# Four fused vision blocks: where ACT loads the table set of Gelu in the second and fourth pass

## The edit

In the hidden-layer part of ACT's step, an explicit load of the table set `gelu_and_others` is put after the copies of the values (and, in the fourth pass, of Y) and ahead of the two waits that come before the first Gelu. Nothing else is edited.

```diff
             @block.scalar
             def _(act):
                 LOG_EXP = "natural_log_exp_and_others"
+                GELU = "gelu_and_others"
...
                     if st.m:
+                        act.preload_act_table_set(GELU)
 
                         st.wait("hd_parts_2", 4)
                         for j in (0, 1):
```

## The computation

```python
def block(x, ...):                       # L1 (second pass) and L3 (fourth pass)
    h = layernorm(x)                     # over 96 channels
    h = windows(roll(h, -3))             # 7 x 7 windows, 49 tokens each
    q, k, v = split(h @ w_qkv + b_qkv)   # 6 heads of 16
    attn = softmax(q @ k.T * scale)      # Exp
    x = x + unroll(attn @ v @ w_proj + b_proj)
    h2 = layernorm(x)                    # rsqrt
    mlp = gelu(h2 @ w_fc1 + b_fc1)       # hidden width 384, exact Gelu
    return x + mlp @ w_fc2 + b_fc2
```

## Where the time went without the edit

| what | before |
|---|---|
| time, median of three | 11,433.82 us |
| the profiled execution's own time | 11,434.82 us |
| its span in the profile | 11,433.0 us |
| TensorE matmuls busy | 10,873.7 us (95%) |
| TensorE weight loads busy | 8,530.3 us (75%) |
| ACT busy | 7,647.9 us (67%) |
| DVE busy | 7,310.2 us (64%) |
| GpSimd busy | 5,844.1 us (51%) |
| table loads of ACT at L1277 | 512, 656.9 us busy, idle before them 603.7 us |
| table loads of ACT at L1284 | 512, 656.9 us busy, idle before them 9.0 us |

### One profiled run, no edit

How to read it: one execution, slowest core, us unless ns; L and a number is a source line. 1 busy time by engine, 2 the same in 40 slices (tenths; PEclk the granted TensorE clock), 3 DMA queues, 4 the chain that set the end, 5 groups by cost and what they waited for, 6 DMA issues and landing times. The chain is left out here.

```text
span 11433.0 us, 395055 instructions
## 1 busy us (share of the span) xinstructions
PE 10873.7 (95%) x160084; PEld 8530.3 (75%) x160084; DVE 7310.2 (64%) x12431; ACT 7647.9 (67%) x13429; POOL 5844.1 (51%) x7492
## 2 busy tenths in 40 slices
PE   6999998999999999999899999998999999999999
PEld 4666666777777777777677777776878778877877
DVE  4555555777777777763476767675666666666665
ACT  4555555777777777763376767675777777777776
POOL 2333334777777777760054444443555555555554
PEclk9999998999999999999999999998999999999999
DMA  2111111222222222226533333331110111011110
GB/s 60 50 46 50 49 40 38 52 51 52 52 51 52 51 51 52 52 49 212 179 81 77 79 77 79 77 80 29 24 25 24 24 25 24 24 25 24 25 24 21
DMA packets 1105566, 617.50 MB, mean 54 GB/s; under 512 B 864636, under 2 KB 1076551, under 8 KB 1099689
## 3 DMA queue, kind: packets, MB, share of 16 engines
q1 hardware_dynamic: 1091368, 552.46, 20.2%
q10 hardware_dynamic: 12288, 38.54, 1.0%
HBM read 307.18 MB, written 282.75 MB: 52 GB/s over the span
## 5 line engine op out<-in xcount | busy, mean ns | idle before, releaser
L1499 POOL TENSOR_TENSOR L_HdL<-L_Hd,L_HdH 128x392 fp32r<-128x392 f32 x1536 | 1573.0, 1024 | 280.8 <-POOL L_HdH L1497 280.1
L1006 PE MATMUL banks<-L_ident,L_PR 113*113 113x113 f32 x9216 | 1201.3, 267 | 1.2 <-DVE L_X L1405 0.7
L1006 PEld LDWEIGHTS banks<-L_ident,L_PR 113*113 113x113 f32 x9216 | 1142.9, 180 | 64.1 <-DVE L_X L1405 9.8
L1497 POOL CAST L_HdH<-L_Hd 128x392 fp32r<-128x392 f32 x1536 | 786.0, 512 | 737.7 <-issue 681.9
L1234 ACT COPY L_PT<-banks 113x452 f32<-113x452 f32 x1792 | 885.9, 538 | 398.7 <-PE banks L1006 398.2
L1250 ACT ACTIVATE L_PR<-L_SX 113x588 f32<-113x588 f32 x1536 | 1087.9, 708 | 51.7 <-DVE L_SX L1377 10.3
L1069 PE MATMUL banks<-L_VB,L_PT 113*49 113x34 f32 x36864 | 1064.0, 213 | 1.4 <-ACT L_PT L1234 1.0
L1277 ACT ACT_TABLE_LOAD x512 | 656.9, 1283 | 603.7 <-PE banks L1013 603.6
L1371 DVE TENSOR_REDUCE L_MX<-banks 113x12 f32<-113x588 f32 x1024 | 783.6, 765 | 432.0 <-PE banks L1052 432.0
L1488 POOL CAST L_XNH<-L_XN 97x392 fp32r<-97x392 f32 x512 | 448.5, 876 | 1159.9 <-DVE L_XN L1418 1159.9
L1069 PEld LDWEIGHTS banks<-L_VB,L_PT 113*49 113x49 f32 x36864 | 1015.9, 126 | 24.9 <-issue 1.5
(11 more groups left out here) (249 smaller groups left out, 28424.8 us busy)
## 6 DMA issues: line engine op xcount, KB each, us to landing
L_X<-after_L SPq DMA_DIRECT2D x768, 147.0 KB
after_L<-L_X SPq DMA_DIRECT2D x512, 147.0 KB
conv_T<-L_norm_by_phase SPq DMA_DIRECT2D x96, 512.0 KB, 3.3
L_norm_by_phase<-L_XP SPq DMA_DIRECT2D x512, 84.0 KB, 2.1
scan_XT<-in_x SPq DMA_DIRECT2D x32, 1176.0 KB, 7.1
L_norm<-L_XA SPq DMA_DIRECT2D x256, 147.0 KB, 1.9
L_conv<-conv_D ACTq DMA_DIRECT2D x96, 392.0 KB, 3.0
L_XR<-L_norm SPq DMA_DIRECT2D x256, 147.0 KB, 2.4
```

The costliest lines, as they stand in the source:

```text
L1006: mm = pe.transpose(bank(TURN[a])[0:SPAN, (k % 4) * SPAN:(k % 4 + 1) * SPAN], PR[:, st.v if lag else st.u, 2 * k:2 * k + 2, :].rearrange(" ...
L1497: pool.tensor_copy(HdH[:, u, j].bitcast(F32R), Hd[:, u, j]).then_inc(s[f"hd_high_{j}"], 1)
L1499: pool.tensor_tensor(HdL[:, u, j].bitcast(F32R), Hd[:, u, j], HdH[:, u, j], ALU.subtract).then_inc(s[f"hd_parts_{j}"], 1)
```

## Timing with the edit

Change in run time: -1.7%.

The changed kernel takes 11,245.12 us (median) against 11,433.11 us before, measured beside it: the ratio is 0.9834, 95% interval 0.9821 to 0.9848, or 188 us less. One of the six executions of the changed kernel ran at a mean granted clock of 0.744 instead of 0.978 and took 12,800 us; the ratio leaves it out. The span of the changed kernel's profiled execution is 11,243.6 us against 11,433.0 us.

The account below looks back on a forecast made before the run. TensorE, nearly always busy, was taken to bound both passes through its remaining waits: 0.23 + 0.60 us, taken as 0.8 us a step, saves 205 us in the fourth pass, plus some 5 us in the second, giving 11,225 us (11,185 to 11,310).

Parts of the forecast that it names:

- The load is hidden in the idle time, and no second load remains: ACT before the first Gelu: the 1.28 us load fills idle time of 1.10 us (fourth pass) and 1.27 us (second).
- The feared case: ACT repeats both loads, the inserted one staying behind the wait: 46 us, giving 11,480 us; slower by over 0.2%: chance 0.03.
- Gelu starts about 1.09 us sooner in the fourth pass: ACT, fourth pass: the load ends at about 9506.09 instead of 9507.19, so Gelu starts when the bank is full.
- TensorE saves 0.23 us at its third hidden product and 0.60 us at the second split: TensorE, fourth pass: Gelu's hold and the split wait vanish, 0.83 us a step, taken as 0.8 us, 205 us over 256 steps.
- The first part: TensorE, fourth pass: Gelu's hold of the third hidden product goes away, 0.23 us a step.
- The second: TensorE, fourth pass: GpSimd's splits move 1.09 us forward, so the 0.60 us wait for the second split vanishes.
- The softmax on ACT: ACT, fourth pass: the softmax moves by only 0.23 us and comes close, so 0.8 us a step is taken, not 0.83.
- The second pass gains next to nothing in its step: GpSimd, second pass: its gapless chain starts from the normalised rows, not Gelu; 0 to 0.1 us a step.
- Some 5 us from the second pass: Second pass, whole: 0 to 0.1 us gained a step, some 5 us in all.

## Afterwards

### Why the prediction was right, and where one term was mis-sized

The forecast was 11,225 us (11,185 to 11,310) and the measured time is 11,245 us. The main cause: in the fourth pass the early table load lets Gelu start sooner, and with it GpSimd's first cast of the Gelu output, by 1.08 us in each step (1.75 us after the first hidden product, not 2.83). TensorE then no longer waits for the second of GpSimd's splits into high and low parts, and the step falls from 13.76 to 13.07 us; over the pass that is 171 of the 188 us. The experiment that shows it kept the load early and held back only GpSimd's first cast of the fourth pass: the kernel took 11,466 us, and nothing of that pass's gain was left.

- **The load is hidden in the idle time, and no second load remains.** Right. There are 512 loads for Gelu in both traces, 656.9 us in all; the idle time before them fell from 603.7 to 9.2 us. The feared case, in which the inserted load stays behind the wait, did not come. The Trainium skill (ScalarE: Activation LUTs, "What ACT_TABLE_LOAD costs") states about 1283 ns for the load and about 1380 ns of drain besides, for every switch to another set. The trace agrees on the first number and not on the second: in the changed kernel the last Y copy of a step ends at 9500.31, the load starts at 9500.33 and Gelu at 9501.62, so the whole switch takes 1.31 us here, and the measurement decides.
- **Gelu starts about 1.09 us sooner in the fourth pass.** Right: it starts 1.10 us after the first hidden product instead of 2.18, and the cast that follows it moved by 1.08 us too.
- **TensorE saves 0.23 us at its third hidden product and 0.60 us at the second split, one behind the other, taken as 0.8 us a step.** This is the term that was mis-sized. The step shrank by 0.69 us, and the fourth pass by 171 us where 205 were forecast. The first part came as said (2.73 to 2.49 us between the two products). The second was worth 0.45 us and not 0.60: from the keys to the second `output` product 0.55 us went away (2.09 to 1.54), and 0.10 us came back in the next stretch, from there to the first turn of the probabilities (0.43 to 0.53). The 0.60 us was the wait of a weight load, and the matmuls from before it still ran during most of that: their own idle time ahead of the same product was 0.25 us. The softmax on ACT, for which the forecast had taken off 0.03 us, shows no wait of TensorE at that turn. The two parts add up only where both go: with the cast held to 3.02 us after the first hidden product, the hold at the third product was gone all the same, and the step took 13.94 us, 0.18 us more than before, as the cast was 0.19 us later. As long as GpSimd's chain ends last, the first part is worth nothing.
- **The second pass gains next to nothing in its step, since GpSimd works there without a gap.** Right: 12.62 to 12.61 us. TensorE comes sooner to the second split and waits 0.82 us instead of 0.61. But GpSimd was not alone in setting the step: with its two copies to XP (rows for the third pass) left out, the kernel before still took 11,428 us, for Gelu held the cast at the same moment; with the early load and without the copies it took 11,163 us and a step of 12.20 us. Each limit hid the other.
- **Some 5 us from the second pass.** Too small: it was 18.8 us, of which 13.3 us at the nine turnarounds of its unrolled loop, which the prediction did not look at. With the load by hand in this pass alone, the kernel took 11,420 us against 11,436 us, and its turnarounds were 11.4 us shorter, so it is no chance of one run.

The two misses go in opposite directions: 34 us too much for the fourth pass and 14 us too little for the second. That the time came out within 20 us is in part luck.

### What to carry to other kernels

A table load of ACT that stands behind a wait can be hidden by loading the set before the wait, as far as the engine idles there (1.10 of the 1.28 us in the fourth pass here). What it is worth is read from the chain that it starts: compare when the consumer (here GpSimd's cast) can start by its own work and when by the data; if both are equal to within hundredths of a microsecond, as in the second pass here, each of the two cures alone leaves the step as it was (12.61 and 12.62 us, with both 12.20). Count the saving of a wait by the distance between two fixed points of the engine's order before and after the wait, not by the idle time of the weight loads: of 0.60 us of it here, 0.45 us came off the step, since part of that time lay under the matmuls ahead of it.

### What the runs showed of the hardware

At the turnaround of the unrolled loop, every 24 steps, TensorE stands still (in the second pass for 3.61 to 4.46 us before the change and for 2.95 to 3.71 us after it), and then its clock falls. The first keys matmuls after one such turnaround of the second pass, before and after (timeline, PE), and the mean over the stretches around it (start:end, length, busy time of PE, PEld, DVE, ACT and POOL, granted clock, DMA share, GB/s).

Kernel before:

```profile
3220.84 0.64 PE L1013 MATMUL banks<-L_XNH,L_WkH 97*96 97x392 f32 x1 [3.61 <-issue]
3221.28 0.53 PE L1013 MATMUL banks<-L_XNL,L_WkH 97*96 97x392 f32 x1
3221.60 0.53 PE L1013 MATMUL banks<-L_XNH,L_WkL 97*96 97x392 f32 x1
...
3216.50:3220.80 4.30, 0.73 (x2) 0.08 (x1) 2.19 (x4) 3.51 (x5) 2.35 (x3) 0.96 0.34 53
3220.80:3225.80 5.00, 4.96 (x19) 4.25 (x21) 0.00 (x0) 0.49 (x1) 2.36 (x3) 0.50 0.16 40
3225.80:3227.80 2.00, 2.00 (x28) 1.69 (x28) 0.63 (x1) 0.45 (x1) 0.00 (x0) 0.63 0.03 8
```

Changed kernel:

```profile
3213.55 0.41 PE L1013 MATMUL banks<-L_XNH,L_WkH 97*96 97x392 f32 x1 [3.37 <-issue]
3213.80 0.34 PE L1013 MATMUL banks<-L_XNL,L_WkH 97*96 97x392 f32 x1
3213.98 0.46 PE L1013 MATMUL banks<-L_XNH,L_WkL 97*96 97x392 f32 x1
...
3209.50:3213.50 4.00, 0.68 (x2) 0.03 (x1) 2.34 (x4) 3.40 (x5) 2.48 (x3) 1.00 0.38 63
3213.50:3214.20 0.70, 0.65 (x3) 0.62 (x4) 0.00 (x0) 0.00 (x0) 0.00 (x0) 0.89 0.13 35
3214.20:3217.20 3.00, 3.00 (x11) 2.55 (x10) 0.00 (x0) 0.49 (x1) 2.16 (x3) 0.50 0.23 59
```

Changed kernel without the copies to XP, its second turnaround of the second pass:

```profile
2581.49 0.64 PE L1013 MATMUL banks<-L_XNH,L_WkH 97*96 97x392 f32 x1 [3.11 <-issue]
2581.92 0.53 PE L1013 MATMUL banks<-L_XNL,L_WkH 97*96 97x392 f32 x1
```

Before, the granted clock is down to 0.50 (1.2 of 2.4 GHz) from the first matmul after 3.61 us of standstill, and for the 5.0 us that follow; the same matmuls take 0.53 instead of 0.34 us. In the changed kernel the standstill is 3.37 us, the granted clock is 0.89 on the mean over the first 0.7 us, and about 3 us pass at 0.50. The nine steps with a turnaround cost 153.2 us in all instead of 166.5, 13.3 us less. The standstills themselves are 6.0 us of that: the nine add up to 29.4 us after the change and to 35.4 us before; the slow stretches are shorter besides. Why both are shorter was not settled. The slow stretch does not follow from the length of the standstill alone, for the changed kernel without the copies to XP stood still for only 3.11 us at its second turnaround and took 0.53 us a matmul right after it; its nine steps took 167.1 us.
